# Attention: other PSUM banks and another order for the second half of the row maxima, and an output product taken by feature halves

## The edit

The score tiles of heads 8 to 15, made for their maxima, are grouped into three units per pair of heads (query chunks 0 and 2 together in banks 3 and 4, chunk 1 in bank 7, chunk 3 in banks 5 and 6). Each unit waits only for the maxima of the same unit of the pair before. The first two pairs are made ahead of the first exponentials, and the other six units, two at a time, behind the second-pass scores of heads 0, 1 and 2. Five heads instead of four go through banks 0 to 2 alone. The maxima are split into parts by four dependent instructions instead of six. The exponentials have eight buffers instead of seven. At the end the first 128 features are transposed and copied ahead of the last group of heads, and their product with `Wo` is issued around the last group's transposes; the product of the other 128 features follows and adds to it. The part of the diff that renames buffers (the eighth exponential buffer lies in the words of the normed input, whose high and low halves now stand apart) is cut.

```diff
@@ -60,9 +60,12 @@
 SIDE_GATE, SIDE_LIN, SIDE_OUT = 7, 1, 6
 STEPS = 2 * DS
 D_SLOTS, H_SLOTS = 3, 3
-P_SLOTS = 7
-OVERLAP = 4
-LATE_TILES = ((3, 4), (5, 7))
+P_SLOTS = 8
+OVERLAP = 5
+LATE_TILES = {2: 3, 3: 5}
+LATE_UNITS = ((0, 2), (1,), (3,))
+UNITS_AFTER = (2, 2, 2, 0)
+FEATURES_AT, ATTN_OUT, NORM_AT = (0, 3), (2, 5), (1, 4)
 RING = 2
 EPS = 1e-5
 HEAD = 4
@@ -295,9 +298,9 @@
         assert a <= RING_AT
         v32 = (v32_0, v32_1)
 
-        kept = [shared[:, at:at + PT_COLS] for at in (parts_at, parts_at + PT_COLS, BESIDE_AT, BESIDE_AT + PT_COLS,
-                                                      RING_AT)] + [spare_words[:, 0:PT_COLS]]
-        pT = [kept + [xnT_words[:, 2 * b * DC * T:2 * b * DC * T + PT_COLS]] for b in range(NB)]
+        pT = [shared[:, at:at + PT_COLS] for at in (parts_at, parts_at + PT_COLS, BESIDE_AT, BESIDE_AT + PT_COLS,
+                                                    RING_AT)]
+        pT += [xnT_words[:, i * PT_COLS:(i + 1) * PT_COLS] for i in range(3)]
         v_four, a = cut(shared, parts_at + 2 * PT_COLS, TC * 4 * 32)
         oT_0, a = cut(shared, a, T)
         assert a == ATTN_W_AT
@@ -313,16 +316,16 @@
         recip, a = cut(route, a, 16)
         assert a <= 1024
 
-        def tile_pair(half, qc):
-
-            if half == 0:
-                return bank(2 * qc, 2).rearrange("p (j t) -> p j t", j=2)
-            a, z = LATE_TILES[qc % 2]
-            return bank(a, z - a + 1).rearrange("p (j t) -> p j t", t=T)[:, 0:z - a + 1:z - a, :]
+        def late_tile(qc):
+
+            if qc == 1:
+                return bank(7).rearrange("p (j t) -> p j t", j=2)
+            first, end = (0, (qc + 1) * P) if qc else (3 * P, 4 * P)
+            return bank(LATE_TILES[max(qc, 2)], 2).rearrange("p (j t) -> p j t", j=2)[:, :, first:end]
 
         def score_bank(h):
 
-            return 0 if h < OVERLAP else 3 * ((h + 1) % 2)
+            return 0 if h < OVERLAP else 3 * (h % 2)
 
         def part_of(parts, c, i):
 
@@ -959,20 +962,23 @@
                     nc.tensor.transpose(bank(MAX_BANKS[half]).bitcast(BF16)[0:w, 0:P],
                                         m_parts[:, half * w:(half + 1) * w], ident_b[:, :]).then_inc(s["mt"], 1)
 
-                def late_tile(i):
-
-                    g, qc = divmod(i, TC)
-                    n = (qc + 1) * P
-                    pe.wait_ge(s["max"], HEAD + (b * 32 + (i - 1)))
-                    if qc == 0 and g % 2 == 0:
+                def late_unit(u):
+
+                    g, i = HH // 2 + u // 3, u % 3
+                    done = sum(len(parts) for parts in LATE_UNITS[:i + 1])
+                    pe.wait_ge(s["max"], HEAD + (b * 32 + (16 if u < 3 else (g - 1) * TC + done)))
+                    if i == 0 and g % 2 == 0:
                         pe.wait_ge(s[f"stacked{g // 2}"], (b + 1) * 16 * 6)
                     for j in range(2):
-                        o = bank(LATE_TILES[qc % 2][j])
                         h = g * 2 + j
-                        nc.tensor.matmul(o[:, 0:n], q_stack[0:MAX_ROW, h * T + qc * P:h * T + (qc + 1) * P],
-                                         k_stack[0:MAX_ROW, h * T:h * T + n], start=True, stop=False)
-                        last = nc.tensor.matmul(o[:, n - P:n], ident_b[:, :], mask_q[:, :], start=False, stop=True)
-                    last.then_inc(s["s1"], 1)
+                        for qc in LATE_UNITS[i]:
+                            n = (qc + 1) * P
+                            o = late_tile(qc)[:, j, :]
+                            nc.tensor.matmul(o, q_stack[0:MAX_ROW, h * T + qc * P:h * T + (qc + 1) * P],
+                                             k_stack[0:MAX_ROW, h * T:h * T + n], start=True, stop=False)
+                            last = nc.tensor.matmul(o[:, n - P:n], ident_b[:, :], mask_q[:, :],
+                                                    start=False, stop=True)
+                    last.then_inc(s["s1"], len(LATE_UNITS[i]))
 
                 def scores(h):
 
@@ -1021,18 +1027,42 @@
                                                    ident[:, :])
                     last.then_inc(s["ot"], 1)
 
+                def tokens_to_features(c):
+
+                    pe.wait_ge(s["otok"], HEAD + b * 4 + 2 + 2 * c)
+                    pe.wait_ge(s["p"], HEAD + b * NH + (NH - 1 + c))
+                    for tc in range(TC):
+                        last = nc.tensor.transpose(bank(FEATURES_AT[c])[:, tc * P:(tc + 1) * P],
+                                                   o_tok[:, tc * D + c * P:tc * D + (c + 1) * P], ident[:, :])
+                    last.then_inc(s["oT_up"], 1)
+
+                def project(c, half):
+
+                    pe.wait_ge(s["oT"], b * DC + c + 1)
+                    if c == 0:
+                        pe.wait_ge(s["p"], HEAD + (b + 1) * NH)
+                        if half == 0:
+                            for j in range(2):
+                                nc.tensor.matmul(bank(ATTN_OUT[j]), ident_b[:, :], zero_b[:, :], start=True, stop=False)
+                    for tc in (2 * half, 2 * half + 1):
+                        last = nc.tensor.matmul(bank(ATTN_OUT[half])[:, (tc % 2) * D:(tc % 2 + 1) * D],
+                                                oT[c][:, tc * P:(tc + 1) * P], WoT[:, c * D:(c + 1) * D],
+                                                start=False, stop=(c == 1 and tc % 2 == 1))
+                    return last
+
                 scores_by_query(0, 2, 0, ((ld["aux"], 16 * 2), (s["vtok"], (b + 1) * DC)))
                 scores_by_query(2, 4, 1, ())
 
-                for i in (16, 17):
-                    late_tile(i)
+                late_unit(0)
                 maxima_to_rows(0)
-                for i in range(18, 24):
-                    late_tile(i)
-                for h in range(OVERLAP):
+                for u in range(1, 6):
+                    late_unit(u)
+                u = 6
+                for h in range(4):
                     scores(h)
-                    late_tile(24 + 2 * h)
-                    late_tile(25 + 2 * h)
+                    for i in range(UNITS_AFTER[h]):
+                        late_unit(u)
+                        u += 1
                 scores(4)
 
                 for hq in range(NH // 4):
@@ -1053,21 +1083,17 @@
                             scores(h + 4)
                     else:
                         outputs_to_tokens(hq - 1)
+                        tokens_to_features(0)
                         values(hq, (0, 1, 2, 3))
-                groups = NH // 4
-                outputs_to_tokens(groups - 1)
+                project(0, 0)
+                outputs_to_tokens(NH // 4 - 1)
+                project(0, 1)
+                tokens_to_features(1)
                 if b == 0:
                     for ch in range(DC):
-                        self.norm_transpose(it + 2, ch, at=2 + ch)
-                pe.wait_ge(s["otok"], HEAD + b * 4 + 4)
-                for c in range(DC):
-                    for tc in range(TC):
-                        last = nc.tensor.transpose(bank(c)[:, tc * P:(tc + 1) * P],
-                                                   o_tok[:, tc * D + c * P:tc * D + (c + 1) * P], ident[:, :])
-                    last.then_inc(s["oT_up"], 1)
-                pe.wait_ge(s["oT"], b * DC + DC)
-                self.down(turn(ATTN, b), [(P, oT[c], WoT[:, c * D:(c + 1) * D]) for c in range(DC)])
-
+                        self.norm_transpose(it + 2, ch, at=NORM_AT[ch])
+                project(1, 0)
+                project(1, 1).then_inc(down_done, 1)
 
         class ScalarProgram:
             def __init__(self, act):
@@ -1496,24 +1522,28 @@
                     act.wait_ge(s["ot"], HEAD + b * 4 + hq)
                     nc.scalar.activation(o_four, bank(6), ACT.Copy).then_inc(s["o4"], 1)
 
+                def features(c):
+
+                    act.wait_ge(s["oT_up"], b * DC + c + 1)
+                    nc.scalar.activation(oT[c], bank(FEATURES_AT[c]), ACT.Copy).then_inc(s["oT"], 1)
+
                 maxima_rows(0)
-                for h in range(OVERLAP + 1):
+                for h in range(OVERLAP):
                     exponential(h)
                 maxima_rows(1)
-                for h in range(OVERLAP + 1, NH):
+                for h in range(OVERLAP, NH):
                     if h == NH - 1:
                         outputs(h // 4 - 1)
                     exponential(h)
                     if h % 4 == 3 and 4 < h < NH - 1:
                         outputs(h // 4 - 1)
+                features(0)
                 if b == 0:
                     self.norm_sd(it + 2)
                 outputs(NH // 4 - 1)
+                features(1)
                 if b == 0:
-                    self.norm_evacuate(it + 2, 1, banks=(2, 3))
-                for c in range(DC):
-                    act.wait_ge(s["oT_up"], b * DC + c + 1)
-                    nc.scalar.activation(oT[c], bank(c), ACT.Copy).then_inc(s["oT"], 1)
```

(46 more changed lines are left out.)

## What the kernel has to compute

```python
# B = 2, S = 512, E = 256, H = 16 heads, D = 16
scores = jnp.einsum('bhqd,bhkd->bhqk', q, k) / math.sqrt(D)
scores = jnp.where(causal[None, None], -jnp.inf, scores)
scores = scores + _alibi_bias(S)[None]
probs = jax.nn.softmax(scores, axis=-1)
out = jnp.einsum('bhqk,bhkd->bhqd', probs, v)
out = out.transpose(0, 2, 1, 3).reshape(B, S, E)
return out @ Wo.T + bo
```

## Where the time went without the edit

| | before |
|---|---|
| time, median of 3 runs | 882.11 us (881.76 to 882.43) |
| the profiled execution | 882.78 us |
| its span in the trace | 881.0 us |
| PE busy | 771.6 us (88%) |
| DVE busy | 549.0 us (62%) |
| ACT busy | 407.5 us (46%) |
| mean granted TensorE clock | 0.951 of full speed |

### Profiler output for the unedited kernel

One profiled execution on the slowest core, in us unless ns is written; L12 is line 12 of the kernel. 1 busy time (PEld: TensorE's weight loads), 2 busy tenths in 40 slices (PEclk: granted clock), 3 DMA queues, 4 the chain that ended last, 5 costly groups with the idle time before them and its releaser, 6 DMA issues.

```text
span 881.0 us, 10843 instructions
## 1 busy us (share of the span) xinstructions
PE 771.6 (88%) x3899; PEld 534.9 (61%) x3899; DVE 549.0 (62%) x952; ACT 407.5 (46%) x600; POOL 254.2 (29%) x189
## 2 busy tenths in 40 slices
PE   3898979978878899988999999996889997886997
PEld 3687645643335566666867777863457774444776
DVE  4444699999879999941465355458444638513543
ACT  3344697765366687611323244521655420453221
POOL 0000069966427888814980000000000010000000
PEclk9999999998979999997998999998999998897999
DMA  9300012222002222225001000142000330000000
GB/s 274 106 1 1 12 60 74 77 68 66 30 25 72 61 78 67 81 70 156 1 1 21 1 1 1 41 121 56 2 1 13 98 97 10 26 1 0 1 1 25
DMA packets 30592, 41.77 MB, mean 47 GB/s; under 512 B 3753, under 2 KB 19955, under 8 KB 30515
## 3 DMA queue, kind: packets, MB, share of 16 engines
q1 hardware_dynamic: 29290, 40.91, 15.7%
q10 hardware_dynamic: 1252, 0.19, 0.3%
HBM read 36.73 MB, written 4.26 MB: 47 GB/s over the span
## 4 chain that ended last, share of the span: by engine, by line
PE 40%; DVE 5%; ACT 3%; DMA 2%; SPq 2%; issue 1%; DVEq 0%; ACTq 0%
PE PS L491 26%; PE PS L1008 2%; PE PS L992 2%; ACT shared L1490 2%; PE PS L551 2%; PE PS L696 1%; DMA scratch_k<-shared 1%; DVE route L1928 1%; PE PS L972 1%; SPq L2125 1%; DMA shared<-scratch_q 1%; PE PS L525 1%; PE PS L995 1%; DVE work_r L1651 1%; PE PS L501 1%
## 5 line engine op out<-in xcount | busy, mean ns | idle before, releaser
L2181 POOL TENSOR_TENSOR shared<-shared,route 128x1024 f32<-128x1024 f32 x64 | 151.8, 2374 | 78.9 <-DVE shared L1885 70.5
L491 PE MATMUL PS<-xnT,weights_r 128*128 128x256 f32 (+1 forms) x744 | 161.9, 366 | 5.4 <-DVE xnT L1627 3.0
L491 PE MATMUL PS<-xnT,work_r 128*128 128x512 f32 (+1 forms) x624 | 157.8, 404 | 0.0
L1885 DVE TENSOR_TENSOR_SCAN shared<-shared,PS 128x512 f32<-128x512 f32 x128 | 148.5, 1200 | 0.0
L491 PEld LDWEIGHTS PS<-xnT,weights_r 128*128 128x128 f32 x744 | 119.6, 194 | 40.3 <-issue 22.2
L491 PEld LDWEIGHTS PS<-xnT,work_r 128*128 128x128 f32 (+1 forms) x624 | 114.9, 189 | 29.0 <-issue 1.4
L809 PE MATMUL PS<-shared,cf 128*128 128x512 f32 x256 | 125.4, 614 | 0.0
L1644 DVE TENSOR_TENSOR gated<-gated,PS 128x512 f32<-128x512 f32 (+1 forms) x52 | 35.6, 685 | 109.0 <-ACT gated L1151 109.0
L1151 ACT ACTIVATE gated<-PS 128x512 f32<-128x512 f32 (+1 forms) x52 | 31.1, 598 | 144.3 <-PE PS L491 139.7
L1435 ACT ACTIVATE shared<-shared,cols 128x512 f32<-128x512 f32 x128 | 83.6, 712 | 22.6 <-DVE shared L1885 18.8
L491 PE MATMUL PS<-weights_r,work_r 128*128 128x256 f32 (+1 forms) x624 | 89.1, 293 | 1.4 <-DVE work_r L1651 1.2
(11 more groups left out here) (208 smaller groups left out, 1106.2 us busy)
## 6 DMA issues: line engine op xcount, KB each, us to landing
route<-scratch_c SPq DMA_DIRECT2D x64, 256.0 KB, 3.2
shared<-in_L_ffn_W_dram SPq DMA_DIRECT2D x3, 1024.0 KB, 9.2
scratch_k<-shared SPq DMA_DIRECT2D x12, 128.0 KB
scratch_q<-shared SPq DMA_DIRECT2D x12, 128.0 KB
shared<-scratch_k SPq DMA_DIRECT2D x8, 192.0 KB
shared<-scratch_q SPq DMA_DIRECT2D x8, 192.0 KB
mamba_w<-in_L_ffn_w_dram SPq DMA_DIRECT2D x2, 704.0 KB, 5.3
beside<-in_L_ffn_w_dram SPq DMA_DIRECT2D x2, 704.0 KB, 7.5
```

Of the source, the lines that this page charges most:

```text
L491: last = nc.tensor.matmul(o, lhs[l], rhs[r], start=(start and i == 0), stop=(stop and i == 2))
L1885: v.tensor_tensor_scan(hst[:, (t % 2 * 2 + j) * T:(t % 2 * 2 + j + 1) * T], decay[t % D_SLOTS][:, j * T:(j + 1) * T], products[:, j * T:(j ...
L2181: nc.gpsimd.tensor_tensor(hc[:, u * 2 * T:(u + 1) * 2 * T].rearrange("p (c t) -> p c t", c=2), hst[:, (t % 2) * 2 * T:(t % 2 + 1) * 2 * T] ...
```

## Measured

The kernel now needs 1.5% less time.

| | before | after |
|---|---|---|
| time, median | 881.93 us (881.68 to 882.43, 4 runs) | 868.78 us (868.14 to 869.44, 4 runs) |
| ratio to before | | 0.985 (95% interval 0.9833 to 0.9867) |
| the profiled execution | 882.78 us | 868.14 us |
| its span | 881.0 us | 866.4 us |

A forecast was written before the change was run, and what follows sets the result against it. No engine was taken as full: VectorE and TensorE take turns on too few banks, and waits on the chain bound attention. 2 x (4.4 + 0.8 + 2.1) = 14.6 us gave 867.5 us, taken as 868.0, between 862.5 and 875.0.

The forecast's parts named there:

- a stage of late maxima that VectorE sets: Late-maxima stage of attention: with a bank set per unit VectorE runs nearly without gaps, 4.4 us saved per batch.
- an eighth exponential buffer: Steady part of attention: one more head's scores cover most of a 1.25 us wait, 0.4 us twice per batch.
- half of the output product moved under the last group's waits: End of attention: 1.9 us of product moves under copy and division, 0.9 us leaves the chain; 2.1 us per batch.
- The way to slower: Late-maxima stage: five serial heads at the low clock, 3.7 us per turn, not 2.3; 885 us; slower, chance 0.03.

## Review

### Why the prediction was right

The forecast was 868.0 us from three gains: a stage of late maxima that VectorE sets, an eighth exponential buffer, and half of the output product moved under the last group's waits. The median was 868.78 us, and all three gains are there. Their sizes were off in both directions: forecast 8.8, 1.6 and 4.2 us for the two batches together, in the traces 8.2, 2.8 and 3.5. That these sum to 14.5 us, against 14.6 forecast, owes something to errors that cancel.

**The main cause** of the 13.2 us is that TensorE may have three units of late score tiles (those of heads 8 to 15, of which VectorE takes the row maxima) in PSUM at once, instead of waiting for the tile two before. The stage of these maxima, from the last early maximum to the first product with the values, gave 8.2 of the 14.5 us that attention became shorter in the traces. VectorE's gaps between the sixteen late maxima fell from 5.15 and 5.06 us to 0.92 and 0.00 in the two batches. When the changed kernel was given back only the wait for the unit two before, with the new banks and order kept, the gaps returned (3.98 and 3.70 us), the stages grew by 4.9 us and the kernel took 871.76 us. With the whole stage as before it took 875.18 us. The other gains are the end of attention, 3.5 us, and the eighth exponential buffer, 2.8 us. The Trainium skill, "PSUM — Partial Sum Buffer", section "PSUM bank collisions raise a hardware error", wants PSUM guarded bank by bank, so tiles that share banks have to take turns. No run here reads and writes one bank at once; the cost of the turns is what the gaps show.

**The clock is part of the gain, but the gaps are there without it.** In batch 0 TensorE's granted clock over the stage was 0.84 before and 0.76 after, and yet the stage shrank by 2.0 us and VectorE's gaps by 4.2 us. Before, VectorE waited 3.3 and 3.1 us of its gaps while the clock was full. After, at the half clock, it waited 0.08 us in batch 0. So the third unit removes gaps at both levels. In batch 1 the clock was 0.73 before and 0.90 after, and the stage shrank by 6.2 us. This may in part be the order's doing: from the last early maximum to the first exponential the clock was 0.50 to 0.69 in all six stages with tile pairs or two units in PSUM, and 0.72 to 0.79 in nine of ten with three, 0.61 in the tenth, batch 0 of after. How much of the 6.2 us is clock was not separated. An estimate: the same stage of batch 0 took 16.7 us at 0.90 in the changed kernel with seven buffers and 19.4 at 0.76 with eight, and no code differs until then; 0.7 us of this is a later start, which leaves 2.0 for the clock.

**Maxima in batch 0: the step that was mis-sized.** The forecast gave both batches 4.4 us, from first exponentials 2.3 us earlier. Batch 0 gained only 2.0 us. Its first exponential came 8.3 us after the last early maximum, 2.0 us later than in batch 1 (6.3). Of these, 0.7 us are a later start: the stacks of heads 8 to 11, moved by DMA, landed at 603.86 us, 0.65 us after that maximum, and TensorE waited for them, as it did before the change. The late tiles ahead of the first exponential took TensorE 6.05 us and not 5.44, at a clock of 0.50 for most of them. Then TensorE stood idle for 0.47 us until the copy of the maxima into the query rows had landed, 4.6 us after it was ready; the old order had hidden that latency altogether. The last 0.2 us are an overlap that only batch 1 has, where the first scores follow the tiles at once. From there on the clock was 0.88 and not 1.00, at its half from 619.9 to 623.3 us, so that the first product with the values took 1.33 us instead of 0.99. Batch 1 gained 6.2 us: its first exponential came 3.6 us earlier and not 2.3. Twice 4.4 was forecast and 2.0 + 6.2 came. That the two errors nearly cancel is luck.

**The eighth buffer was under-sized**, 0.8 us per batch forecast and 1.4 found. Before, TensorE waited until 630.61 us for an exponential that itself waited for its buffer; the forecast took its 1.25 us less one head's scores, 0.4 us, and did so twice. With eight buffers the turn of four heads took 6.47 us (628.26 to 634.73) against 7.16 (630.61 to 637.77): 0.7 us each. The scores of the head in between last about 0.85 us of the 1.38 us between the product's end and the next scores, which leaves 0.5; and the first matmul after such a wait shows 0.39 us against 0.22 when it follows on others. Timed as a pair on one chip, with the copy of the maxima on another queue, seven buffers cost 2.2 us; a run with seven buffers alone took 867.67 us, no more than with eight; in its trace the maxima stage of batch 0 was 2.7 us shorter, by an earlier start (0.7 us) and a higher clock and not by the buffers.

**The end was over-sized**, 2.1 us per batch forecast and 1.75 found in both. The forecast added up 1.9 us of product that moves ahead and 0.9 us of transposes and copy that leave the chain, less 0.6 us by which TensorE's pieces outlast the waits (that makes 2.2, not 2.1). In batch 1 the product behind the last copy fell from 3.73 to 2.01 us, 1.7. From the start of the last transposes to that product it took 1.83 us before and 1.28 after, 0.55 less and not 0.9: the transposes of the second half of the features had stood under the copy of the first already, so that little more than one copy went. The stretch ahead of them, from the end of the product with the values, grew from 2.1 to 2.7 us, by the 0.6 that was forecast; two products with zeros (0.38 us) are in it. With the old end put back the stage took exactly its old 10.1 and 10.2 us.

**The way to slower did not come.** It needed the lower clock through five single heads with late units between them. In batch 0 these took one head per 2.3 us (611.50, 613.79, 616.08, 618.37 us for the exponentials' starts), at a granted clock of 1.0. (The forecast's own figures for this case, 4 us later per batch and half of it paid back, make 886 us and not the 885 that it gives.)

### What to carry to other kernels

When two engines pass tiles through PSUM and neither is busy all the time, look at the gaps between the reader's rows and at how far ahead the writer may run. If the writer has other work in between, as the scores of a head here, two tiles in flight can be too few: here a third was worth 4.9 us in two stages, the better clock that came with it included, and all reordering together 1.5. Once such a stage gets shorter, look for a transfer that the old order had covered. It can be the next limit, but read what it costs from the idle time of the engine that waits for it and not from its latency: 0.5 us of 4.6 here. A buffer added to a ring is worth the whole wait that it removes, including the slower first instruction of the engine that waited. A stage read from the trace shows this where medians spread by more than the effect.

### What the runs showed of the hardware

- A copy of 24 KB whose bytes have moved after 1.9 us with nothing else under way took 3.83 to 4.89 us to land in the five traces in which it was on the chain while the stacks of four heads were being moved. A queue of its own did not shorten it (4.75 and 4.89 us), and two thirds of its packets ran only as those of the stacks ended. TensorE stood idle for it for 0.34 to 1.41 us.
- With tiles only two ahead, TensorE's granted clock was 0.50 in the first 8.9 us of batch 1's stage, in which it was busy for 7.4 us; with three ahead it was 0.71 over 5.5 us in the same batch. So a stage in which engines take turns may lose twice, by the turns and by the clock; no run held the clock fixed to tell the two apart.
- The layers ahead of attention, whose code no experiment touched, moved the start of batch 0's late stage between 600.2 and 603.4 us from one trace to the next. One trace's span alone is therefore no measure of a change in attention.
